# Cross-attention and feed-forward kernel on one core: how the first batch is prepared, with a quarter of the W2 permutation done by TensorE

## The chip, the core and the metric

The kernel runs on one core of one Trainium2 chip. The metric is the device time of one execution, in microseconds. Three runs of the kernel before took 599.48, 601.57 and 601.86 us: the median is 601.57 us. The profile comes from one more execution.

## What is computed

Four batches of 512 rows by 512 columns go through an attention-like product and a feed-forward layer, each with a residual:

```python
x = x + xattn(layernorm(x), ctx)     # both operands rounded to fp8 in blocks, then dequantised
x = x + ffn(layernorm(x), W1, W2, W3)
# xattn: einsum('emk,enk->emn', xq, wq); xq has a scale per row and 128 columns, wq one per 128x128 block
# ffn:   hidden = silu(x @ W1.T) * (x @ W3.T)        (H = 2048)
#        out    = fwht(hidden) @ W2.T                (a Hadamard transform over all 2048 columns)
```

## The kernel before, in words

There is no loop over tiles that a scheduler orders. Each engine has its own hand-written list of instructions, and semaphores tie the lists together. An engine takes its list strictly in order, so an instruction that waits holds everything behind it on that engine.

**Phases.** Per batch, a *gate phase* (`gate_phase`, L461) runs over 16 chunks `j` of 128 hidden columns: 12 matmuls for W1 into `ps_g` and 12 for W3 into `ps_u` (`project`, L452; fp16 high and low halves make three products for each of four column blocks). ScalarE applies silu (L679), VectorE multiplies (`hidden`, L1019), ScalarE and VectorE store the product as a high and a low half (`high_h`, L686; `hidden_low`, L1026). A *down phase* (`down_phase`, L491) then runs 48 matmuls for each of four row tiles against W2 (L507).

**The first batch** has work ahead of it and beside it:

- *W2 is transformed once* (the Hadamard transform is moved from the hidden values to W2). A 128x512 piece `t` (16 of them) is turned by four TensorE transposes (`turn_w2`, L388) into `ps_d`, copied by ScalarE (`stage_w2`, L570), multiplied by the 128x128 Hadamard matrix (`mix_w2`, L396), copied again (`store_w2`, L575). After each four pieces the block (one of four, `dc`, 1 MB) is written to DRAM (`write_mixed`, L579) and read back with its rows permuted (`read_first`, L584, on ScalarE's queue, `read_mixed`, L320, on SyncE's). Sixteen *folds* (`fold_w2`, L406) multiply it by the second Hadamard factor, and ScalarE puts each into place (`place_w2`, L592).
- *The rows are quantised* in eight units, four of the context and four of x (`quantise`, L882). VectorE scales a unit (L886), masks the exponent bits into `mb` (L889) and forms the rounding constant from them (L892). GpSimd adds and subtracts the constant (`round_tile`, L786 and L790). A DMA transpose turns the unit (`turn_q`, L303); TensorE multiplies the turned units (`product`, L436; `side_product`, L449, for row tile 2); VectorE (`add_product`, L947) or ScalarE and GpSimd (L603, L797) add the results to x.
- *The rows are normalised again* into z, split into a high and a low half, turned by TensorE (`turn_first_z`, L419) and copied into `zt`, mostly by ScalarE (`store_first_z`, L657; the last low half by VectorE, L984). The gate phase starts once `zt` and all places are done (L465 to L470).
- *W1 and W3* arrive in 16 pairs of 256 KB through a ring of four slots: load (L287), sum of squares on ScalarE (`norm_w13`, L612), a power-of-two scale on VectorE (L993), high half on ScalarE (L620), low half on VectorE (`low_w13`, L1006), DMA transpose (L294). SyncE's list alternates these (`refill_w13`, L323). In the first batch's gate phase, iteration `j` prepares pair `j + 3`, and the second batch's rows are quantised beside it.
- *The scaled halves of W2* (`high_w2` L671, `low_w2` L1031, 16 each) are made at the end of the first gate phase and the start of the first down phase.

In the other batches W1, W3 and W2 are ready, and TensorE's matmuls follow one another.

The lines that set the end of the preparation:

```python
pe.wait_ge(zt_stored, 2 * TI - 1)      # L466, first batch only
pe.wait_ge(last_stored, 1)
pe.wait_ge(side_scaled, KC)
pe.wait_ge(w2_placed, HC)
pe.wait_ge(g_used, main_before(1))
```

and the start of a down group: `hlo_done` of the first 15 chunks, and for chunk `c` the count `w2_lo_done` of `c + 1` (L502 to L504).

## Time and profile before

| what | value |
|---|---|
| median of 3 runs | 601.57 us |
| the profiled execution | 599.12 us |
| its span (first to last instruction) | 597.3 us |
| TensorE matmuls busy | 560.9 us (94%) |
| TensorE weight loads busy | 253.6 us (42%) |
| VectorE / ScalarE / GpSimd busy | 350.0 / 210.4 / 117.6 us |
| mean granted TensorE clock | 0.991 |
| packets of the 16 DMA engines | 49.91 MB, mean 84 GB/s |

The span begins with the first instruction and ends with the last one; the 1.8 us between span and time lie around it. A share over the whole span mixes four kinds of stretch: the preparation before the first matmul of a gate phase, the first gate phase, the first down phase, and the rest. They have to be read one by one.

### The profile page before, as it was taken

The page shows a single profiled execution, that of the slowest core. Times are in us where ns is not written, and L with a number is a line of the kernel's source. Part 1 is how long each engine was busy: PE and PEld are TensorE (multiplying, and loading weights), DVE is VectorE, ACT ScalarE, POOL GpSimd, SP SyncE. Part 2 cuts the span into 40 slices and gives each one's busy share as a digit, 9 for nine tenths or more (in the row PEclk, how much of TensorE's full clock was granted, in tenths as well). Part 3 has the DMA queues.
Part 4 walks back from the last instruction along what each step waited for, and adds up shares of the span by engine and source line. Part 5 has one row for each costly group of instructions (what it writes and reads, how often), then busy time and mean ns, then how long its engine had stood idle before and what let it go on. Part 6 is the DMA issues. An engine that isn't in the chain of part 4 may idle for free.

```text
span 597.3 us, 7107 instructions
## 1 busy us (share of the span) xinstructions
PE 560.9 (94%) x2530; PEld 253.6 (42%) x2530; DVE 350.0 (59%) x815; ACT 210.4 (35%) x389; POOL 117.6 (20%) x105
## 2 busy tenths in 40 slices
PE   2876899989999999999999999999999999999997
PEld 1432344433434444444444444444444444444443
DVE  6987689878788748776663167876751122222101
ACT  1766877897553211332221022332130122222000
POOL 1763513311106015430000034510000000000000
PEclk9898999998999999999999999999999999999999
DMA  8999967999201421210013031000022000000000
GB/s 283 289 205 312 328 141 169 213 236 232 60 1 34 100 89 35 66 41 2 0 20 86 19 99 26 19 18 2 0 50 74 19 0 2 1 0 1 18 19 35
DMA packets 87763, 49.91 MB, mean 84 GB/s; under 512 B 65712, under 2 KB 74160, under 8 KB 87472
## 3 DMA queue, kind: packets, MB, share of 16 engines
q1 hardware_dynamic: 79328, 44.22, 29.0%
q10 hardware_dynamic: 8400, 5.24, 3.3%
q8 instruction: 20, 0.33, 0.2%
q14 instruction: 15, 0.12, 0.1%
HBM read 25.33 MB, written 8.39 MB: 56 GB/s over the span
## 4 chain that ended last, share of the span: by engine, by line
PE 78%; DVE 6%; ACT 5%; DMA 5%; issue 2%; SPq 2%; POOL 0%; ACTq 0%; DVEq 0%
PE ps_d L507 24%; PE ps_g L456 24%; PE ps_u L456 23%; PE ps_g L396 2%; DVE wn L1006 2%; PE ps_x L436 2%; DMA h_lo<-w_mixed_dram 1%; PE ps_d L388 1%; DMA ring<-in_L_ffn_W_dram 1%; DMA w<-in_L_ffn_W_dram 1%; DMA w<-wn 1%; PE ps_u L406 1%; ACT wn L620 1%; DVE x_sb L947 1%; SPq L294 1%
## 5 line engine op out<-in xcount | busy, mean ns | idle before, releaser
L456 PE MATMUL ps_g<-zt,w 128*128 128x512 f16 x768 | 177.9, 382 | 4.4 <-DMA w<-wn 2.8
L456 PE MATMUL ps_u<-zt,w 128*128 128x512 f16 x768 | 176.2, 379 | 0.0
L507 PE MATMUL ps_d<-w2s,h_hi 128*128 128x512 f16 x512 | 152.2, 379 | 3.5 <-issue 1.8
L456 PEld LDWEIGHTS ps_g<-zt,w 128*128 128x128 f16 x768 | 75.4, 98 | 97.3 <-DMA w<-wn 3.8
L456 PEld LDWEIGHTS ps_u<-zt,w 128*128 128x128 f16 x768 | 75.0, 98 | 90.8 <-DVE ps_d L1019 0.8
L507 PE MATMUL ps_d<-w2s,h_lo 128*128 128x512 f16 x256 | 97.0, 379 | 0.0
L1019 DVE SCALAR_TENSOR_TENSOR ps_d<-hid,hid_sc,ps_u 128x512 f32<-128x512 f32 x64 | 48.1, 752 | 73.5 <-PE ps_u L456 60.0
L686 ACT CAST h_hi<-ps_d 128x512 f16<-128x512 f32 x64 | 37.4, 584 | 151.7 <-DVE ps_d L1019 151.7
L679 ACT ACTIVATE hid<-ps_g,silu_sc 128x512 f32<-128x512 f32 x64 | 43.7, 683 | 97.9 <-PE ps_g L456 97.9
L507 PEld LDWEIGHTS ps_d<-w2s,h_hi 128*128 128x128 f16 x512 | 49.5, 98 | 65.2 <-issue 5.3
L786 POOL TENSOR_TENSOR zb<-zb,mb 128x512 f32<-128x512 f32 x28 | 37.4, 1336 | 151.2 <-DVE mb L892 143.6
L1026 DVE TENSOR_TENSOR h_lo<-ps_d,h_hi 128x512 f16<-128x512 f32 x64 | 44.2, 690 | 37.9 <-ACT h_hi L686 37.9
L947 DVE SCALAR_TENSOR_TENSOR x_sb<-ps_x,coef,x_sb 128x128 f32<-128x128 f32 x224 | 61.1, 342 | 6.5 <-PE ps_x L436 6.3
L1066 DVE SCALAR_TENSOR_TENSOR x_sb<-ps_d,outmul,x_sb 128x512 f32<-128x512 f32 x16 | 11.9, 748 | 81.0 <-PE ps_d L507 81.0
L507 PEld LDWEIGHTS ps_d<-w2s,h_lo 128*128 128x128 f16 x256 | 25.0, 98 | 30.2
L790 POOL TENSOR_TENSOR qb<-zb,mb 128x512 f16<-128x512 f32 x28 | 36.2, 1294 | 3.8
L817 POOL TENSOR_TENSOR rs<-ve,half 128x1 f32<-128x1 f32 x16 | 9.6, 604 | 99.0 <-DVE ve L961 99.0
L436 PE MATMUL ps_x<-qt_ctx,qt_x 128*128 128x512 f16 x56 | 21.6, 389 | 4.3 <-DVE x_sb L947 4.3
L1006 DVE SCALAR_TENSOR_TENSOR wn<-ring,sc,wn 128x512 f16<-128x512 f32 x32 | 24.4, 802 | 1.0 <-ACT wn L620 0.8
L396 PE MATMUL ps_g<-h_lo,had 128*128 128x512 f32 x32 | 19.2, 684 | 3.3 <-ACT h_lo L570 3.3
L620 ACT ACTIVATE wn<-ring,sc 128x512 f16<-128x512 f32 x32 | 21.4, 716 | 1.3 <-DVE sc L987 1.3
L641 ACT ACTIVATE zb<-x_sb,nm,rs 128x512 f32<-128x512 f32 x12 | 9.7, 808 | 33.2 <-DVE nm L966 23.4
(106 smaller groups left out, 393.4 us busy)
## 6 DMA issues: line engine op xcount, KB each, us to landing
ring<-in_L_ffn_W_dram SPq DMA_DIRECT2D x32, 256.0 KB, 3.5
ctx_sb<-in_ctx_dram SPq DMA_DIRECT2D x16, 256.0 KB, 4.1
x_sb<-in_x_dram SPq DMA_DIRECT2D x16, 256.0 KB, 3.8
w<-in_L_ffn_W_dram SPq DMA_DIRECT2D x16, 256.0 KB, 6.8
out_dram<-x_sb SPq DMA_DIRECT2D x16, 256.0 KB, 2.0
w_mixed_dram<-h_hi ACTq DMA_DIRECT2D x2, 1024.0 KB, 5.9
w_mixed_dram<-w2s ACTq DMA_DIRECT2D x2, 1024.0 KB, 11.5
w<-w_mixed_dram SPq DMA_DIRECT2D x2, 1024.0 KB, 8.4
```

The costliest lines, as they stand in the source:

```text
L396: nc.tensor.matmul(ps_g[:, t % 2, :], had[:], stage[t % 2], start=True, stop=True).then_inc(w2_mixed, 1)
L436: nc.tensor.matmul(ps_x[:, n % 2, :], qt_x[:, kb, i * P:(i + 1) * P], qt_ctx[:, kb, :], start=True, stop=True).then_inc(g_ready, 1)
L456: last = nc.tensor.matmul(bank, w13[:, w, wt, j * P:(j + 1) * P], zt[:, z, :], start=n == 0, stop=n == 3 * KC - 1)
L507: last = nc.tensor.matmul(ps_d[:, i % 2, :], ht[:, at:at + P], cols(w2s_f16, (2 * c + s) * D, D), start=n == 0, stop=n == 3 * HC - 1)
L679: nc.scalar.activation(hid[:, j % 2, :], ps_g[:, j % 2, :], ACT.Silu, scale=cols(silu_sc, j, 1)).then_inc(silu_done, 1)
L686: nc.scalar.copy(cols(h_hi, j * S, S), ps_d[:, j % 2, :]).then_inc(hhi_done, 1)
L786: nc.gpsimd.tensor_tensor(v, v, mb[:, k, :], ALU.add).then_inc(pool_step, 1)
L790: nc.gpsimd.tensor_tensor(qb[:, u % 4, :], v, mb[:, k, :], ALU.subtract).then_inc(q_done, 1)
L947: last = nc.vector.scalar_tensor_tensor(out=y, in0=ps_x[:, n % 2, nb * P:(nb + 1) * P], scalar=cols(coef, (i * KC + kb) * TI + nb, 1), in1 ...
L1006: nc.vector.scalar_tensor_tensor(out=wn[:, s, D:2 * D], in0=ring[:, s, :], scalar=cols(sc13, j * 2 + w, 1), in1=wn[:, s, 0:D], op0=ALU.mul ...
L1019: nc.vector.scalar_tensor_tensor(out=ps_d[:, k, :], in0=hid[:, k, :], scalar=cols(hid_sc, j, 1), in1=ps_u[:, k, :], op0=ALU.mult, op1=ALU. ...
L1026: nc.vector.tensor_tensor(cols(h_lo, j * S, S), ps_d[:, j % 2, :], cols(h_hi, j * S, S), ALU.subtract).then_inc(hlo_done, 1)
```

## The change

Everything concerns the first batch and the preparation of W2.

- One W2 block of four (`dc` = 3; `AGAIN` is 3) no longer goes through DRAM. Its four pieces are mixed with the operands swapped, so the result lies the other way; four times four TensorE transposes of strided columns (`turn_again`) and a ScalarE copy (`stage_again`) give what the reading back gave. It is folded first, the three other blocks after it.
- In `quantise`, for the first batch, the masked exponents go to PSUM (`ps_u`) instead of `mb`, and the scale factors are read from PSUM (`ps_x`) instead of SBUF.
- SyncE issues the context turns between the last three pairs of W2 loads, and reads the first W2 block back between the x turns; ScalarE issues no read any more. The load of the third batch's context moves from the middle of the first gate phase to its end.
- The last four places and all low halves of `zt` move from ScalarE to VectorE (`place_late`, `store_low_z`).
- ScalarE normalises x in three portions, and squares the first W1/W3 pair between W2 pieces instead of after them.
- The scales of W2 are computed one chunk later in the gate phase, and the high and low halves of W2 follow in another order.

```diff
+    AGAIN = KC - 1
+    LATE = HC - 4
+    FOLDS = [(dc, n) for dc in range(AGAIN, KC) for n in range(4)] + [(dc, n) for dc in range(AGAIN) for n in range(4)]
+    NA = 4 * (KC - AGAIN)
...
-            for t in range(HC):
+            for t in range(10):
                 load_w2(t)
+            for u in range(TI):
+                turn_q(0, u)
+                if u < 3:
+                    load_w2(10 + 2 * u)
+                    load_w2(11 + 2 * u)
...
-            for u in range(NQ):
+            for u in range(TI, NQ):
                 turn_q(0, u)
-            read_mixed(1)
+                if u == TI + 1 and AGAIN > 2:
+                    read_mixed(0)
...
-                if j == 8:
-                    load_ctx(2)
                 if j in (9, 11, 13):
                     turn_q(1, TI + (j - 9) // 2)
+            load_ctx(2)
...
+            def turn_again(f):
+                if f < NA:
+                    dc, n = FOLDS[f]
+                    pe.wait_ge(w2_stored, 4 * dc + 4)
+                    pe.wait_ge(w2_staged, HC + f - 1)
+                    for k in range(4):
+                        last = nc.tensor.transpose(
+                            ps_d[:, f % 2, k * P:(k + 1) * P],
+                            y1[dc][:, 4 * n + k::HC], eye32[:])
+                    last.then_inc(w2_turned, 1)
...
             def fold_w2(f):
                 dc, n = FOLDS[f]
-                if n == 0:
+                if f < NA:
+                    pe.wait_ge(w2_staged, HC + f + 1)
+                elif n == 0:
                     pe.wait_ge(perm_in[dc], 16)
...
+            def stage_again(f):
+                if f < NA:
+                    stage_w2(HC + f)
...
-                if t == 3:
-                    for i in range(TI):
-                        normalise_x(0, i)
-                if t == 14:
-                    read_first()
+                if t == 4:
+                    normalise_x(0, 0)
+                    normalise_x(0, 1)
+                if t in (5, 6):
+                    normalise_x(0, t - 3)
+                if t in (13, 14):
+                    norm_w13(0, junk_first, (t - 13,))
...
-                nc.vector.tensor_scalar(mb[:, k, :].bitcast(I32), v.bitcast(I32), EXPONENT, None,
+                exponents = mb[:, k, :] if b else ps_u[:, 0, :]
+                if 0 < n < NQ:
+                    dve.wait_ge(v_done, n)
+                nc.vector.tensor_scalar(exponents.bitcast(I32), v.bitcast(I32), EXPONENT, None,
                                         ALU.bitwise_and).then_inc(dve_step, 1)
                 dve.wait_ge(dve_step, step.next())
-                nc.vector.tensor_scalar(mb[:, k, :], mb[:, k, :], LEAST_NORMAL, ROUNDER, ALU.max,
+                nc.vector.tensor_scalar(mb[:, k, :], exponents, LEAST_NORMAL, ROUNDER, ALU.max,
...
+            def store_low_z(i):
+                dve.wait_ge(zlo_turned, i + 1)
+                nc.vector.tensor_copy(zt[:, KC:2 * KC, i * P:(i + 1) * P], blocks(z_turn(ps_d, 1))).then_inc(zlo_stored, 1)
+
+            def place_late(f):
+                dc, n = FOLDS[f]
+                dve.wait_ge(w2_folded, f + 1)
+                nc.vector.tensor_copy(w2s[:, 4 * n + 2:4 * n + 6, dc * P:(dc + 1) * P],
+                                      blocks(ps_u[:, f % 2, :])).then_inc(late_placed, 1)
...
-                if j in (14, 15):
-                    low_w2(4 * j - 54)
-                    low_w2(4 * j - 53)
                 hidden(0, j)
...
-                if j >= 14:
-                    low_w2(4 * j - 52)
+                if j == 14:
+                    weight_scales()
+                if j == 15:
+                    low_w2(4)
                 hidden_low(0, j)
...
-                if j == 13:
-                    weight_scales()
-                    low_w2(0)
-                if j >= 13:
-                    low_w2(4 * j - 51)
+                if j == 14:
+                    for c in range(4):
+                        low_w2(c)
...
-            for c in range(10, HC):
+            for c in range(5, HC):
                 low_w2(c)
```

**How the order moves, first place.** TensorE, after the last W2 mix: `ps_x<-qt_ctx,qt_x` is a product, `ps_g<-qt_ctx,qt_x` a side product (row tile 2), `ps_u<-...,had` a fold, `ps_d<-eye,h_hi` a turn of `turn_again`; the brackets hold the semaphores waited for. Before:

```order
L436 MATMUL ps_x<-qt_ctx,qt_x 128x512 [waits q_in3,q_in0,q_in2,q_in1]
L436 MATMUL ps_x<-qt_ctx,qt_x 128x512
L436 MATMUL ps_x<-qt_ctx,qt_x 128x512 [waits g_used] x2
L406 MATMUL ps_u<-h_lo,had 128x512 [waits had2_done,perm_in0]
L436 MATMUL ps_x<-qt_ctx,qt_x 128x512 [waits g_used,q_in1]
L406 MATMUL ps_u<-h_lo,had 128x512
L436 MATMUL ps_x<-qt_ctx,qt_x 128x512 [waits g_used]
L449 MATMUL ps_g<-qt_ctx,qt_x 128x512 [waits w2_stored,q_in2]
```

With the change:

```order
L474 MATMUL ps_x<-qt_ctx,qt_x 128x512 [waits g_used]
L439 MATMUL ps_u<-h_lo,had 128x512 [waits v_done,had2_done,w2_staged]
L423 MATMUL ps_d<-eye,h_hi 128x128 [waits w2_staged,w2_stored]
L423 MATMUL ps_d<-eye,h_hi 128x128 x3
L474 MATMUL ps_x<-qt_ctx,qt_x 128x512 [waits g_used]
L439 MATMUL ps_u<-h_lo,had 128x512 [waits w2_staged]
L487 MATMUL ps_g<-qt_ctx,qt_x 128x512 [waits w2_stored,q_in2]
L423 MATMUL ps_d<-eye,h_hi 128x128 [waits w2_staged,w2_stored]
L423 MATMUL ps_d<-eye,h_hi 128x128 x3
L474 MATMUL ps_x<-qt_ctx,qt_x 128x512 [waits g_used,q_in1]
```

The first fold no longer waits for a block to come back from DRAM (`perm_in0`), and the first side product, which waits for the third x turn (`q_in2`), now stands ahead of the fifth product (the one with `q_in1`) and of the third fold.

**Second place.** VectorE, last lines before the first gate phase (`hid<-zb,hid` is a low half of z, `zt<-ps_d` a copy into `zt`, `w2s<-ps_u` a late place, `wn<-ring,sc,wn` a low half of W1 or W3). Before:

```order
L1006 SCALAR_TENSOR_TENSOR wn<-ring,sc,wn 128x512 x2
L966 TENSOR_SCALAR nm<-mv,rs 128x1
L978 TENSOR_SCALAR zb<-x_sb,mv,rs 128x512 x2
L972 TENSOR_TENSOR hid<-zb,hid 128x512 x2
L993 TENSOR_SCALAR tb<-sq 128x2
L987 TENSOR_SCALAR sc<-tb 128x2
L987 TENSOR_SCALAR silu_sc<-tb 128x1
L987 TENSOR_SCALAR hid_sc<-tb 128x1
L984 COPY zt<-ps_d 128x4x128
```

With the change:

```order
L1034 TENSOR_TENSOR hid<-zb,hid 128x512 [waits last_zs,zhi_done]
L1045 COPY zt<-ps_d 128x4x128 [waits zlo_turned]
L1050 COPY w2s<-ps_u 128x4x128 [waits w2_folded]
L1040 TENSOR_SCALAR zb<-x_sb,mv,rs 128x512 [waits first_zlo]
L1050 COPY w2s<-ps_u 128x4x128 [waits w2_folded]
L1034 TENSOR_TENSOR hid<-zb,hid 128x512 [waits last_zs,zhi_done]
L1045 COPY zt<-ps_d 128x4x128 [waits zlo_turned]
L1050 COPY w2s<-ps_u 128x4x128 [waits w2_folded] x2
L1045 COPY zt<-ps_d 128x4x128 [waits zlo_turned]
```

VectorE now holds seven more copies here, one `zt` copy further up; they were ScalarE's.

**Third place.** VectorE at the end of the first gate phase, chunks 14 and 15 (`ps_d<-hid,hid_sc,ps_u` is `hidden`, `h_lo<-ps_d,h_hi` is `hidden_low`, `w2s<-w2s,rowmul` is `low_w2`). Before:

```order
L1059 TENSOR_SCALAR outmul<-gpeaks,gs 128x1
L1031 SCALAR_TENSOR_TENSOR w2s<-w2s,rowmul 128x512 x4
L1019 SCALAR_TENSOR_TENSOR ps_d<-hid,hid_sc,ps_u 128x512
L1031 SCALAR_TENSOR_TENSOR w2s<-w2s,rowmul 128x512
L1026 TENSOR_TENSOR h_lo<-ps_d,h_hi 128x512
L1031 SCALAR_TENSOR_TENSOR w2s<-w2s,rowmul 128x512 x3
L1019 SCALAR_TENSOR_TENSOR ps_d<-hid,hid_sc,ps_u 128x512
L1031 SCALAR_TENSOR_TENSOR w2s<-w2s,rowmul 128x512
L1026 TENSOR_TENSOR h_lo<-ps_d,h_hi 128x512
L1031 SCALAR_TENSOR_TENSOR w2s<-w2s,rowmul 128x512 x7
```

With the change:

```order
L1126 TENSOR_SCALAR outmul<-gpeaks,gs 128x1
L1093 TENSOR_TENSOR h_lo<-ps_d,h_hi 128x512
L1098 SCALAR_TENSOR_TENSOR w2s<-w2s,rowmul 128x512 x4
L1086 SCALAR_TENSOR_TENSOR ps_d<-hid,hid_sc,ps_u 128x512
L1098 SCALAR_TENSOR_TENSOR w2s<-w2s,rowmul 128x512
L1093 TENSOR_TENSOR h_lo<-ps_d,h_hi 128x512
L1098 SCALAR_TENSOR_TENSOR w2s<-w2s,rowmul 128x512 x11
```

Chunk 14's product and its low half now come ahead of the first low halves of W2; five low halves of W2 instead of nine come ahead of chunk 15's low half.

## Rows read from the trace of the kernel before

**Rows 1.** Windows by stage: stretch, length; busy us (instructions) per engine; PEclk, DMA, GB/s

```profile
0.00:75.40 75.40, 49.99 (x178) 24.07 (x178) 57.44 (x140) 47.11 (x97) 37.66 (x34) 0.95 0.96 281
75.40:163.20 87.80, 84.92 (x384) 37.82 (x384) 73.85 (x177) 66.24 (x135) 19.86 (x17) 0.98 0.82 179
163.20:212.50 49.30, 45.78 (x209) 19.83 (x209) 37.82 (x100) 19.99 (x40) 10.98 (x11) 1.00 0.17 41
212.50:597.30 384.80, 380.20 (x1761) 171.90 (x1759) 180.86 (x399) 77.09 (x120) 49.06 (x43) 1.00 0.11 29
```

**Rows 2.** Timeline of VectorE, one quantised unit of x: start, us, engine, line, tiles

```profile
32.36 0.68 DVE L886 TENSOR_TENSOR w2s<-w2s,xinv 128x512 f32<-128x512 f32 x1
...
33.08 1.38 DVE L889 TENSOR_SCALAR mb<-w2s 128x512 int32<-128x512 int32 x1
...
35.80 0.68 DVE L886 TENSOR_TENSOR w2s<-w2s,xinv 128x512 f32<-128x512 f32 x1
```

**Rows 3.** Timeline of VectorE: the same step beside an idle GpSimd, and a step that reads PSUM

```profile
85.70 0.43 DVE L889 TENSOR_SCALAR mb<-zb 128x512 int32<-128x512 int32 x1
...
82.29 0.69 DVE L1026 TENSOR_TENSOR h_lo<-ps_d,h_hi 128x512 f16<-128x512 f32 x1 [0.26 <-ACT h_hi L686]
```

**Rows 4.** Timeline of GpSimd: first step of the first unit of x, both of the last

```profile
28.75 1.27 POOL L786 TENSOR_TENSOR hid<-hid,mb 128x512 f32<-128x512 f32 x1 [2.28 <-DVE mb L892]
...
39.38 1.26 POOL L786 TENSOR_TENSOR w2s<-w2s,mb 128x512 f32<-128x512 f32 x1 [0.36 <-DVE mb L892]
40.79 1.27 POOL L790 TENSOR_TENSOR qb<-w2s,mb 128x512 f16<-128x512 f32 x1
```

**Rows 5.** Third and fourth turn of x (issue), and all four: us from issue to landing

```profile
39.05 4.25 SPq L303 DMA_TRANSPOSE qt_x<-qb  x2
...
DMA to landing us min/median/max: 4.5/7.7/8.9
```

**Rows 6.** Timeline: first fold, fifth product's sums, end of the last row statistics

```profile
46.52 1.23 PE L406 MATMUL ps_u<-h_lo,had 128*128 128x512 f32 x2 [2.34 <-DMA h_lo<-w_mixed_dram]
...
48.22 1.13 DVE L947 SCALAR_TENSOR_TENSOR x_sb<-ps_x,coef,x_sb 128x128 f32<-128x128 f32 x4 [0.88 <-PE ps_x L436]
...
64.88 0.15 DVE L961 TENSOR_SCALAR ve<-mv 128x1 f32<-128x1 f32 x1
```

**Rows 7.** Waits of VectorE, 47 to 65.1 us: us in total, times, longest

```profile
DVE x_sb L947 <- PE ps_x L436: 2.5, 3, 1.0
DVE tb L993 <- ACT zt L612: 1.4, 1, 1.4
```

**Rows 8.** Windows, the tail of the preparation (columns as in rows 1)

```profile
65.10:75.40 10.30, 6.74 (x35) 2.76 (x33) 4.55 (x13) 10.21 (x22) 2.75 (x4) 1.00 1.04 293
```

**Rows 9.** Groups by line, 0 to 76 us: ScalarE's places (count, busy us, mean ns)

```profile
L592 ACT COPY w2s<-ps_u 128x512 f32<-128x512 f32 x16 | 9.3, 606 | 7.3 <-PE ps_u L406 7.3
```

**Rows 10.** Timeline of TensorE, first gate phase: first chunk, and the stall

```profile
75.44 2.75 PE L456 MATMUL ps_g<-zt,w 128*128 128x512 f16 x12 [1.58 <-ACT w2s L592]
78.03 2.75 PE L456 MATMUL ps_u<-zt,w 128*128 128x512 f16 x12
...
135.59 4.45 PE L456 MATMUL ps_g<-zt,w 128*128 128x512 f16 x12 [2.69 <-DMA w<-wn]
```

**Rows 11.** Chain of waits at the stall: the transfer that ends it (start, us)

```profile
129.77 5.77 DMA w<-wn
```

**Rows 12.** Timeline of VectorE: products of chunks 0 and 12

```profile
80.89 0.76 DVE L1019 SCALAR_TENSOR_TENSOR ps_d<-hid,hid_sc,ps_u 128x512 f32<-128x512 f32 x1 [1.37 <-PE ps_u L456]
...
149.00 0.75 DVE L1019 SCALAR_TENSOR_TENSOR ps_d<-hid,hid_sc,ps_u 128x512 f32<-128x512 f32 x1
```

**Rows 13.** Timeline, first down group: its first and last chunk, two low halves of W2

```profile
165.13 0.59 PE L507 MATMUL ps_d<-w2s,h_hi 128*128 128x512 f16 x2 [1.79 <-issue]
...
176.24 0.38 PE L507 MATMUL ps_d<-w2s,h_lo 128*128 128x512 f16 x1
...
173.32 1.41 DVE L1031 SCALAR_TENSOR_TENSOR w2s<-w2s,rowmul 128x512 f16<-128x512 f32 x2 [0.19 <-ACT w2s L671]
```

More of the change, by code:

```diff
@@ L167, in xattn_ffn @@
         z_in = [sem(f"z_in{k}") for k in range(2)]
-        perm_out = [sem(f"perm_out{dc}") for dc in range(KC)]
-        perm_in = [sem(f"perm_in{dc}") for dc in range(KC)]
+        perm_out = [sem(f"perm_out{dc}") for dc in range(AGAIN)]
+        perm_in = [sem(f"perm_in{dc}") for dc in range(AGAIN)]
         y_out = [sem(f"y_out{i}") for i in range(TI)]
@@ L395, in mix_w2 @@
                     pe.wait_ge(w2_stored, t - 1)
-                nc.tensor.matmul(ps_g[:, t % 2, :], had[:], stage[t % 2], start=True, stop=True).then_inc(w2_mixed, 1)
+                if t // 4 < AGAIN:
+                    last = nc.tensor.matmul(ps_g[:, t % 2, :], had[:], stage[t % 2], start=True, stop=True)
+                else:
+                    for k in range(4):
+                        last = nc.tensor.matmul(ps_g[:, t % 2, k * P:(k + 1) * P], cols(stage[t % 2], k * P, P), had[:],
+                                                start=True, stop=True)
+                last.then_inc(w2_mixed, 1)
+            def turn_again(f):
[3 more added lines that the diff above has]
+                    pe.wait_ge(w2_staged, HC + f - 1)
+                    for k in range(4):
+                        last = nc.tensor.transpose(
+                            ps_d[:, f % 2, k * P:(k + 1) * P],
+                            y1[dc][:, 4 * n + k::HC], eye32[:])
+                    last.then_inc(w2_turned, 1)
             def fold_w2(f):
                 dc, n = FOLDS[f]
-                if n == 0:
+                if f < NA:
+                    pe.wait_ge(w2_staged, HC + f + 1)
+                elif n == 0:
                     pe.wait_ge(perm_in[dc], 16)
@@ L433, in product @@
                 n = main_number(b, i, kb)
+                if b == 0 and g == 1:
+                    pe.wait_ge(v_done, NQ)
                 if n >= 2:
@@ L529, in _ @@
             mix_w2(HC - 1)
-            for g in range(4):
-                product(0, g)
-            fold_w2(0)
+            product(0, 0)
+            turn_again(0)
+            product(0, 1)
+            turn_again(1)
+            product(0, 2)
+            fold_w2(0)
+            turn_again(2)
+            product(0, 3)
+            fold_w2(1)
+            side_product(0, 0)
+            turn_again(3)
             product(0, 4)
-            fold_w2(1)
+            fold_w2(2)
+            turn_again(4)
+            side_product(0, 1)
             product(0, 5)
-            side_product(0, 0)
-            side_product(0, 1)
+            fold_w2(3)
+            turn_again(5)
+            side_product(0, 2)
             product(0, 6)
-            fold_w2(2)
+            side_product(0, 3)
             product(0, 7)
-            side_product(0, 2)
-            fold_w2(3)
+            fold_w2(4)
+            turn_again(6)
             product(0, 8)
-            side_product(0, 3)
-            for g in range(9, 12):
-                fold_w2(g - 5)
-                product(0, g)
-            for f in range(7, 10):
-                fold_w2(f)
-            turn_first_z(0)
+            fold_w2(5)
+            turn_again(7)
+            product(0, 9)
+            turn_first_z(0)
+            fold_w2(6)
+            product(0, 10)
+            fold_w2(7)
+            product(0, 11)
+            fold_w2(8)
+            fold_w2(9)
             fold_w2(10)
+            turn_first_z(1)
             fold_w2(11)
-            turn_first_z(1)
             fold_w2(12)
@@ L605, in scale_side, with norm_w13 @@
                 last.then_inc(side_scaled, 1)
-            def norm_w13(j, junk):
-                for w in range(2):
+            def norm_w13(j, junk, ws=(0, 1)):
+                for w in ws:
                     act.wait_ge(w_in[slot(j, w)], nth(j))
@@ L654, in store_first_z @@
             def store_first_z(i):
[L655 to L658 removed]
+                act.wait_ge(zhi_turned, i + 1)
+                nc.scalar.copy(zt[:, 0:KC, i * P:(i + 1) * P], blocks(z_turn(ps_d, 0))).then_inc(zt_stored, 1)
             def square_w2(m):
[L661 removed]
+                act.wait_ge(w2_placed, LATE)
+                act.wait_ge(late_placed, HC - LATE)
                 if m:
@@ L739, in _ @@
                     square_w2(j - 2)
[L740 to L742 removed]
                 if j == 15:
[L744 to L746 removed]
+                    for c in (4, 5):
+                        high_w2(c)
                 high_h(0, j)
@@ L826, in _ @@
             root_z(0, 0)
-            for kb in range(KC):
-                add_side(0, kb)
+            add_side(0, 0)
+            add_side(0, 1)
+            first_z(0, True)
+            add_side(0, 2)
             root_z(0, 1)
-            first_z(0, True)
+            add_side(0, 3)
+            root_z(0, 2)
             first_z(1, True)
-            root_z(0, 2)
             root_z(0, 3)
```

185 lines of the change are left out of this document (91 added, 94 removed).

## Prediction

> **What bounds the kernel now.** I read the windows by stage first, because the shares of the whole span hide the stages. Four stretches stand there [rows 1]: a preparation of 75.4 us, the first gate phase of 87.8, the first down phase of 49.3, and 384.8 us in which TensorE is busy for 380.2. The reader is to see that the last stretch has nothing to give (the change does not touch it) and that the first three each hold some time in which TensorE stands still. Whatever ends earlier there ends the kernel earlier by the same amount, since TensorE binds all that follows. The profiled execution took 599.12 us, 2.45 below the median of 601.57; I form the sum against the execution and give the forecast as the median plus the sum. A difference under 0.5% (3.0 us) I count as no change, which is about what a measurement of this kernel can tell.
>
> The timelines come second. In the quantising, VectorE's unit begins every 3.44 us (32.36 to 35.80) and its masking step takes 1.38 us [rows 2]; the same step takes 0.43 us where GpSimd is idle [rows 3]. GpSimd needs 2.68 us for its two steps and then stands for 0.36 us until VectorE is done [rows 4]. So in this stretch each engine slows the other, and VectorE, not GpSimd, sets the pitch. Then come TensorE's first fold, which waits 2.34 us for a block of W2 from DRAM, the fifth product's sums at 48.22, and the last row statistics, which end at 65.03 [rows 6]. In these 16.8 us VectorE waits 3.0: 1.6 for TensorE (2.5 in the row, less the 0.88 just ahead of 48.22) and 1.4 for ScalarE [rows 6, 7]. In the tail of 10.3 us ScalarE is busy for 10.21 and VectorE for 4.55 [rows 8]: ScalarE binds. In the gate phase a half chunk takes 2.59 us (75.44 to 78.03), and at 135.59 TensorE has waited 2.69 us for a turned pair, after which the next 12 matmuls take 4.45 instead of 2.75 [rows 10]; the turn itself took 5.77 us [rows 11].
>
> **The change part by part.**
>
> *Quantising through PSUM.* The masked exponents and the factors go to PSUM. No row before shows the masking step with a PSUM result beside GpSimd. From below it costs 0.43 us; the neighbour that reads PSUM takes 0.69 [rows 3]; from above it costs what it cost, 1.38. I take 0.70, since the result or the operand lies in PSUM as in that row. A unit is then 0.68 + 0.70 + 0.70, about 2.1 us, below GpSimd's 2.68, so GpSimd sets the pitch. The start moves too: the first unit of x came to GpSimd at 28.75, after a wait of 2.28 for VectorE [rows 4]. The last portion of x is now normalised three W2 pieces later, while VectorE needs 1.3 us less for a unit; I put this start at 29.5. Four units of 2.7 us end the last rounding at 40.3; it ended at 42.06 [rows 4]. The third unit of x is rounded at 37.6 and its turn issued at 38.0, against 39.05 [rows 5].
> The Trainium skill, "VectorE: DVE Perf Modes", section "Why PSUM operands drop a tier", has a rule that speaks against this edit: any PSUM operand holds fp32 work to the 1x rate. By row 0.43 the unit would take 1.55 us, by that rule about 2.1. Both lie under 2.68, so only the last unit moves, by some 0.5 us: the sum would be −6.9 instead of −6.4.
>
> *One W2 block stays on TensorE.* It adds 16 small swapped multiplications in place of four, 32 fp32 transposes of 128 columns and eight ScalarE copies of about 0.6 us (as a place, [rows 9]), and takes away a write and a read of 1 MB. The first fold need not wait the 2.34 us. But TensorE's list now has the first side product, which waits for the third x turn, ahead of the fifth product. With the turn issued at 38.0 and the longest landing of 8.9 us [rows 5] it comes at 46.9; the fifth product's sums then start at 48.0 instead of 48.22: almost nothing won here. The last W2 loads, queued behind the context turns, go out when the third context unit is rounded, by my estimate at 24, and the pieces come up for turning near 33.5; a landing as long as the longest turn's, 8.9, hides them. If the third turn lands in the shortest time of 4.5 us, the sums start near 44.6, where the first four sums bind.
>
> *From the fifth sums to the last statistics.* The list of VectorE holds the same work as before, 16.8 − 3.0, or 13.8 us. The waits should go, since TensorE no longer waits for DRAM and ScalarE's squares stand earlier; I leave 0.5 for what remains of them. The statistics then end at 48.0 + 13.8 + 0.5 = 62.3 instead of 65.0: −2.7.
>
> *The tail.* Four places of 0.6 us [rows 9] and three low copies (some 0.5 each, one place's price from above) leave ScalarE: 3.9 us. They land on VectorE, whose 4.55 becomes 8.4; with 0.6 us for hand-overs I take 9.0 instead of 10.4: −1.4. **Preparation: −4.1**, the gate phase starting near 71.3. Bounds: −7.5 (early landing, 3.4 more), −2.3 (tail unchanged and the waits partly kept).
>
> *Gate phase.* The load of the third batch's context ran beside the turn of 5.77 us [rows 11]; it is moved to the end. If the turn comes in time, 2.69 us and the slow 1.7 (4.45 − 2.75) are won, 4.4 together. But VectorE's products pace 68.1 us over 12 chunks (80.89 to 149.00) [rows 12], 5.68 a chunk, against 5.18 for TensorE. It falls 6.0 us behind in that time. Two buffers let TensorE run ahead by 3 × 2.59 less a product's 0.75, that is 7.0. So from chunk 13 on every further step of VectorE stalls TensorE, and part of the 4.4 comes back there. I take −1.6, with 0 and −4.4 as ends, nearer to nothing because the lag uses nearly all of the slack.
>
> *Down phase.* Before, four low halves of W2, which wait for W2's peaks, stand ahead of chunk 14's product, and the first group starts 1.79 us late; it ends at 176.46, 13.3 after the gate phase [rows 13]. Pure matmuls would take 48 × 0.216, 10.4 us. Now it starts at once, but 11 of 16 low halves are made from 3.1 us on, after chunk 15's low half; at 0.70 [rows 13] and 0.1 between, the last is there at 11.9 and the group ends at 12.55: −0.7. Ends: 0 and −2.
>
> Sum: −4.1 − 1.6 − 0.7 = −6.4. Against the profiled execution 592.7, against the median **595** us.
>
> **The rivals.**
>
> *Rival 1, more is won.* The third turn lands in 4.5 us, the gate stall goes for good: −7.5 − 4.4 − 0.7 = −12.6, or 589 us. For it: turns do land in 4.5 us [rows 5], and DMA has one block less to carry. Against it: three of four landings were slower, and VectorE's pace.
>
> *Rival 2, nothing much happens.* GpSimd still slows a step with only one operand in SBUF, and the pitch stays 3.44; VectorE, with seven more copies, binds the tail as ScalarE did; the gate stall reappears two chunks later. Preparation −2.3, gate 0: 599 us. For it: GpSimd's steps are slowed as well (its 2.68 is the undisturbed value). Against it: the factor three between 1.38 and 0.43.
>
> *Rival 3, slower.* The first down group needs low half c for chunk c from c = 5 on, and these come at 0.8 us while three matmuls take 0.65. TensorE then pauses at each of 11 chunks; after the pause at 135.59 it ran 12 matmuls in 4.45 us, near half speed (1.2 GHz instead of 2.4) [rows 10]. If the whole group ran so, 48 × 0.216 = 10.4 us are lost against −5.7 won elsewhere: 606 us. It decides once over 27 of the 48 matmuls (5.7/0.216) run at half clock. For it: the pauses are certain. Against it: the group before also waited in places, within 13.3 us, and its granted clock was 1.00 in that stage [rows 1].
> [...]
>
> **How the numbers follow.** Forecast 0.60, rival 1 0.16, rival 2 0.15, rival 3 0.09. Faster than by 3.0 us are the forecast but for 0.02 of it, rival 1, and 0.02 of rival 2: 0.76. Within 3.0 us: 0.13 and 0.02, 0.15. Slower: rival 3, 0.09. The range goes from 587 (rival 1 with 2 us more) to 600.5 (rival 2 with its start late by 1.5 us), which leaves out rival 3 and the far ends of the others. The forecast's own range is 591 to 598.
>
> **What would show it.** Right: steps to and from PSUM at 0.7 us with none at 1.38 among the first batch's, and a pitch near 2.7; the first side product near 47; the gate phase's first matmul near 71.3; a gate phase of about 86.2 us with its waits at chunks 13 to 15 on VectorE; a down group without the wait of 1.79 and with short pauses from chunk 5. Wrong: masking steps that still take over 1 us, a turn landing later than 15 us after issue (it would pass the fifth sums by 5 us), TensorE waiting on a VectorE copy at the gate's start after 75, a W2 piece waiting for its load, or a granted clock under 0.8 in the first down group.

## The result, and the profile after

The changed kernel took 593.42 us (median of 4 runs, 592.47 to 594.49) against 601.06 us for the kernel before: ratio 0.9875, 95% interval 0.9849 to 0.9901. The forecast was 595.0, in a range from 587.0 to 600.5. The profiled execution is 6.6 us shorter than the one of before (span 590.7 against 597.3); the sum had said 6.4.

The windows by stage of the changed kernel (stretch, length, busy us and instructions of PE, PEld, DVE, ACT, POOL, then PEclk, DMA share, GB/s) answer to [rows 1], and the last line to [rows 8]:

```profile
0.00:71.90 71.90, 50.51 (x218) 27.89 (x219) 59.33 (x144) 44.93 (x93) 36.24 (x34) 0.98 0.89 255
71.90:158.00 86.10, 84.24 (x387) 37.25 (x388) 75.78 (x181) 67.27 (x136) 19.85 (x17) 1.00 0.86 191
158.00:206.00 48.00, 45.83 (x208) 19.39 (x207) 37.12 (x99) 19.63 (x38) 10.96 (x11) 1.00 0.18 42
206.00:590.70 384.70, 380.02 (x1760) 171.82 (x1758) 180.90 (x399) 77.02 (x120) 48.97 (x43) 1.00 0.11 29
...
62.60:71.90 9.30, 7.08 (x36) 3.15 (x35) 8.29 (x18) 5.98 (x13) 1.86 (x2) 1.00 0.74 148
```

The last stage has kept its length. In the tail VectorE now has 8.29 us of work and ScalarE 5.98; before it was 4.55 and 10.21.

The timeline of the changed kernel (start, us, engine, line, tiles; in brackets the idle time ahead and what ended it), in the order of the argument: the quantising steps, SyncE's issues of the turns of x and of the read between them, the third turn's way from issue to landing (this one line from the chain of waits: start, us, what), the first side product, the fifth product's sums and the end of the last statistics.

```profile
32.95 0.69 DVE L948 TENSOR_SCALAR ps_u<-w2s 128x512 int32<-128x512 int32 x1
33.67 0.69 DVE L951 TENSOR_SCALAR mb<-ps_u 128x512 f32<-128x512 f32 x1
...
36.27 1.28 POOL L843 TENSOR_TENSOR qb<-w2s,mb 128x512 f16<-128x512 f32 x1
37.58 1.27 POOL L839 TENSOR_TENSOR w2s<-w2s,mb 128x512 f32<-128x512 f32 x1
...
32.21 4.45 SPq L310 DMA_TRANSPOSE qt_x<-qb  x2
36.71 1.56 SPq L327 DMA_DIRECT2D h_lo<-w_mixed_dram  x1
38.32 3.40 SPq L310 DMA_TRANSPOSE qt_x<-qb  x2
...
38.32 7.16 DMA qt_x<-qb
...
45.52 0.39 PE L487 MATMUL ps_g<-qt_ctx,qt_x 128*128 128x512 f16 x1 [1.82 <-DMA qt_x<-qb]
...
46.61 1.13 DVE L1007 SCALAR_TENSOR_TENSOR x_sb<-ps_x,coef,x_sb 128x128 f32<-128x128 f32 x4 [1.47 <-PE ps_x L474]
...
62.45 0.15 DVE L1021 TENSOR_SCALAR ve<-mv 128x1 f32<-128x1 f32 x1
```

The steps through PSUM take 0.69 us beside GpSimd, and GpSimd no longer waits for VectorE (its first step took 1.26 after a wait of 0.36 in [rows 4]). The third unit of x is rounded at 37.55, but its turn is issued at 38.32: SyncE was in the read of a W2 block for 1.56 us. The turn then takes 7.16 us to land, at 45.48; the block that was read ahead of it had landed at 44.34. TensorE waits 1.82 us for that turn, where it waited 2.34 for the block from DRAM [rows 6].

The timeline of TensorE in the changed kernel: the gate phase's first half chunk, its two longest waits, the first matmul of the down phase:

```profile
71.92 2.75 PE L494 MATMUL ps_g<-zt,w 128*128 128x512 f16 x12 [0.93 <-DVE zt L1045]
...
137.73 2.76 PE L494 MATMUL ps_u<-zt,w 128*128 128x512 f16 x12 [0.70 <-DMA w<-wn]
...
152.35 2.76 PE L494 MATMUL ps_g<-zt,w 128*128 128x512 f16 x12 [0.99 <-DMA w<-wn]
...
157.54 0.59 PE L546 MATMUL ps_d<-w2s,h_hi 128*128 128x512 f16 x2
```

One wait of 2.69 us with a slow half chunk behind it [rows 10] has become two short ones at full speed, and the wait of 1.79 us ahead of the down phase [rows 13] is gone. The first group ends at 169.77. The terms, forecast and measured between the same points:

| term | forecast | measured |
|---|---|---|
| fifth sums start (48.22 before) | −0.2 | −1.6 |
| from there to the last statistics (16.8) | −2.5 | −0.8 |
| tail to the gate's first matmul (10.4) | −1.4 | −1.1 |
| gate phase (87.9) | −1.6 | −2.3 |
| end of the gate phase to the end of the first group | −0.7 | −0.9 |
| sum of the terms | −6.4 | −6.7 |
| after the first group | none | +0.1 |

The second term was to save 2.5 and saved 0.8. The 3.0 us of waits did go (0.2 are left), but 2.0 us of slower steps came. These lines of the timeline show them: VectorE's low half of the first W1/W3 pair and a step on two columns, beside GpSimd's work on z and row tile 2.

```profile
52.42 2.30 DVE L1073 SCALAR_TENSOR_TENSOR wn<-ring,sc,wn 128x512 f16<-128x512 f32 x2
54.65 1.23 DVE L1060 TENSOR_SCALAR tb<-sq 128x2 int32<-128x2 int32 x1
...
52.62 1.56 POOL L861 TENSOR_TENSOR hid<-zb,hid 128x512 f16<-128x512 f32 x1
54.14 1.71 POOL L850 TENSOR_TENSOR x_sb<-x_sb,mb 128x512 f32<-128x512 f32 x1
```

The same two steps take 1.40 and 0.16 us in the tail of this trace (at 64.15 and 71.74). GpSimd's work on z (L861) stood behind all of row tile 2 before; the change moves its first part up, so that it and the rest of row tile 2 fall into VectorE's work.

### The profile page after: what moved, and what is told of

It is laid out like the page before. It is cut to its first block, busy times and chain, and to the rows that moved or that the text cites. A ratio compares the mean times of both kernels' runs of the same rounds, so it can differ in the third digit from the quotient of the medians.

```text
span 590.7 us, 7209 instructions
## 1 busy us (share of the span) xinstructions
PE 560.6 (95%) x2570; PEld 256.3 (43%) x2570; DVE 353.1 (60%) x822; ACT 208.8 (35%) x386; POOL 116.0 (20%) x105
## 4 chain that ended last, share of the span: by engine, by line
PE 72%; DVE 11%; DMA 5%; ACT 4%; issue 3%; SPq 2%; POOL 2%; ACTq 0%; POOLq 0%; DVEq 0%
PE ps_d L546 24%; PE ps_g L494 22%; PE ps_u L494 21%; DVE wn L1073 3%; DMA ring<-in_L_ffn_W_dram 2%; PE ps_x L474 2%; DVE x_sb L1007 1%; DMA qt_x<-qb 1%; DMA w<-in_L_ffn_W_dram 1%; SPq L301 1%; DVE h_lo L1093 1%; PE ps_g L409 1%; DVE ps_d L1086 1%; PE ps_u L439 1%; PE ps_d L400 1%
## 5 line engine op out<-in xcount | busy, mean ns | idle before, releaser
L1073 DVE SCALAR_TENSOR_TENSOR wn<-ring,sc,wn 128x512 f16<-128x512 f32 x32 | 25.7, 843 | 0.9 <-ACT wn L671 0.7
L1034 DVE TENSOR_TENSOR hid<-zb,hid 128x512 f16<-128x512 f32 x14 | 9.7, 689 | 16.2 <-ACT hid L694 15.2
```

The lines of the kernel that those rows point to most:

```text
L1073: nc.vector.scalar_tensor_tensor(out=wn[:, s, D:2 * D], in0=ring[:, s, :], scalar=cols(sc13, j * 2 + w, 1), in1=wn[:, s, 0:D], op0=ALU.mul ...
```

## The experiments

Two limits first. The kernel before, measured again beside these runs, gave medians from 599.88 to 602.85 us, so ratios are compared, not times. And traces with the same preparation lists (the changed kernel, the second, third and eighth run) start the gate phase at 71.92, 71.63, 74.06 and 72.32: one trace cannot show 1 us there. From the gate's first matmul to the down phase's first, the changed kernel and the six runs that touch neither that stage nor the W2 blocks nor the tail's division took 85.3 to 86.1 us, and their first group 12.1 to 12.6.

**The exponents in SBUF again.**

```diff
-                exponents = mb[:, k, :] if b else ps_u[:, 0, :]
+                exponents = mb[:, k, :]
```

(and the factors read from `cmax` and `xinv`).

> The changed kernel with the exponents of the first batch kept in SBUF again, and the factors too; all else as changed. Theory (quantising sets the start of the third turn of x and the first sums): the masking steps beside GpSimd take 1.38 us again, the pitch of a unit of x is about 3.4 us instead of 2.7, the third unit is rounded some 2 us later, the fifth product's sums start 1 to 2.5 us later than 46.6, and the gate phase starts at 73.2 to 74.5 instead of 71.9; time 594.5 to 596. Rival (TensorE and ScalarE with the 16 pieces of W2, which end at 38.8, set the start and the quantising is hidden beside them): the steps slow down, but the gate phase starts within 0.5 us of 71.9 and the time is 593.4 within 1 us.

Ratio 0.9847 (0.9821 to 0.9873): not slower. Its timeline has the slow steps and the pitch of 3.4 us back, and the fifth sums no later (the line `DMA qt_x<-qb` is again from the chain of waits):

```profile
32.59 1.38 DVE L948 TENSOR_SCALAR mb<-w2s 128x512 int32<-128x512 int32 x1
...
36.87 1.53 POOL L843 TENSOR_TENSOR qb<-w2s,mb 128x512 f16<-128x512 f32 x1
...
38.43 4.70 SPq L310 DMA_TRANSPOSE qt_x<-qb  x2
...
38.43 6.37 DMA qt_x<-qb
...
45.94 1.13 DVE L1007 SCALAR_TENSOR_TENSOR x_sb<-ps_x,coef,x_sb 128x128 f32<-128x128 f32 x4
```

The third unit is rounded at 38.40 instead of 37.55, but its turn leaves at 38.43 instead of 38.32: SyncE's list had held it in the changed kernel. The rival is right that this edit is hidden, but not for the W2 pieces alone. Here the turn leaves 0.02 us after its data and still lands at 44.80, 1.2 us behind the block that was read ahead of it (43.63); in the changed kernel it landed 1.1 us behind it. The traces show the same in all nine runs with this order (the changed kernel and the runs up to the ninth, without the one with two blocks): the third turn was issued between 37.15 and 39.22 and landed 0.2 to 1.2 us behind the block. The earliest issue (37.15, with the late places on ScalarE) landed at 45.39, as late as the changed kernel's. So the transfer of the block, and not only SyncE's list, hides the faster quantising.

**The context's load in the middle of the gate phase.**

```diff
+                if j == 8:
+                    load_ctx(2)
...
-            load_ctx(2)
```

> The changed kernel with the load of the third batch's context back in the middle of the first gate phase. Theory (that load slows the turn of a W1/W3 pair that TensorE waits for): the stall near chunk 10 or 11 comes back, with the half clock behind it; from the gate's first matmul to the down phase's first it takes 87 to 88.5 us instead of 85.6; time 595 to 596.5. Rival (VectorE's pace makes the pairs late, wherever the load stands): 85.6 within 0.5 us and the time unchanged.

Ratio 0.9882 (0.9855 to 0.9909), 86.36 us from gate to down. The timeline has a wait of 1.95 us back at chunk 11, but without the half clock:

```profile
130.72 2.76 PE L495 MATMUL ps_g<-zt,w 128*128 128x512 f16 x12 [1.95 <-DMA w<-wn]
```

This is 0.3 us above the spread of the other traces and below what the theory asked for. A pair late by 1.95 us there lengthened the phase by 0.7 us against the changed kernel's, whose wait of 0.70 us at chunk 12 is gone in return. The slow half chunk of 1.7 us, which this run did not have either, is the larger part of the 2.3 us won in the gate phase. Why it ran slow once was not settled.

**The order of W2's halves as before.**

```diff
-                if j == 14:
-                    weight_scales()
...
+                if j == 13:
+                    weight_scales()
+                    low_w2(0)
+                if j >= 13:
+                    low_w2(4 * j - 51)
```

(with the rest of that order, on ScalarE too).

> The changed kernel with the scales of W2 and the order of its high and low halves as before (scales at chunk 13, nine low halves ahead of chunk 15's). Theory: the first down group starts 1.5 to 2 us after the gate phase and then takes 11.3 instead of 12.2 us, so the down phase ends about 1 us later: time 594 to 595. Rival (both orders wait for the same last low half of W2): the later start is won back in the group, the end moves by less than 0.3 us.

Ratio 0.9907 (0.9874 to 0.9940). The timeline:

```profile
74.06 2.75 PE L494 MATMUL ps_g<-zt,w 128*128 128x512 f16 x12 [1.02 <-DVE zt L1051]
...
155.77 0.15 DVE L1121 TENSOR_SCALAR gs<-gpeaks 128x1 int32<-128x1 int32 x1 [1.91 <-POOL gpeaks L901]
...
160.35 0.75 DVE L1092 SCALAR_TENSOR_TENSOR ps_d<-hid,hid_sc,ps_u 128x512 f32<-128x512 f32 x1
...
162.74 0.59 PE L546 MATMUL ps_d<-w2s,h_hi 128*128 128x512 f16 x2 [2.95 <-issue]
```

The peaks are used 81.7 us after the gate's start, the gate phase is 2.2 us shorter than before, and so the wait for chunk 14's product grows from 1.79 to 2.95. From the end of the gate phase to the end of the group it takes 15.0 us (2.95 + 12.04) instead of 12.2. Before the change it was 13.1, so 1.9 of the 2.2 us won in the gate phase are given back: in this trace the new order is worth 2.8 us. Part of that is the clock: after the wait of 2.95 us the granted clock was 1.00 to 163.3, 0.50 from 165.0 to 166.5, and 1.00 again from 167.0. The theory's place is right, its size (1 us) too small. The ratios, whose intervals overlap, do not show it, and this gate phase started 2.1 us late for no reason in the edit.

**The late places and low copies on ScalarE again** (`LATE = HC`, `store_first_z` copies both halves).

> The changed kernel with the last four places and the first three low halves of zt on ScalarE again. Theory (the tail is bound by ScalarE's work, 3.9 us of which went to VectorE): from the last row statistics to the gate's first matmul it takes 10.3 to 11 us instead of 9.3, the gate phase starts at 73 to 73.6, time 594.5 to 595.5. Rival (VectorE binds the tail as ScalarE did, so the handover is worth nothing): within 0.4 us of 71.9, or earlier.

Ratio 0.9877 (0.9839 to 0.9915), inconclusive by times. The tail took 10.1 us from the last statistics at 62.5, 0.8 more, which is a little under the theory's 10.3 to 11, and the first half chunk then ran near half speed:

```profile
72.64 4.39 PE L494 MATMUL ps_g<-zt,w 128*128 128x512 f16 x12 [2.18 <-ACT zt L707]
```

**All four W2 blocks through DRAM.**

```diff
-    AGAIN = KC - 1
+    AGAIN = KC
...
+            write_mixed(3)
```

(six products and two side products ahead of the first fold, no `turn_again`, no `stage_again`).

> The changed kernel with all four W2 blocks through DRAM; products and side products stand ahead of the first fold, ScalarE has no copies of turned pieces. Theory (the block on TensorE only takes away a wait that has other cover; the third turn of x and VectorE's sums set the pace): the fifth sums start within 0.7 us of 46.6, and the gate phase starts 0 to 1.2 us later than 71.9, the more so as one block more is written and read beside the turns; time 593.4 to 594.8. Rival (the round trip through DRAM was what bound the preparation): the first folds come after 45 and hold the places and the tail, the gate phase starts 2.3 us later or more; time over 595.5.

Ratio 0.9965 (0.9946 to 0.9984): the only undone part whose interval lies clear of the changed kernel's, 0.9% or 5 us. The time is the rival's, over 595.5 us, but its reason shows only in part. The run's profiled execution (595.92) is the fastest of ten, so the trace shows only part of the loss, 3.4 us: the fifth sums start 0.9 us later, from there to the last statistics it takes 1.0 more, the preparation ends at 73.81, 1.9 later, and gate to down takes 87.1 us, 1.5 more. The first fold comes at 46.94, but no fold waits for a block from DRAM. ScalarE stands for the first W1 pair:

```profile
35.13 0.63 ACT L653 ACTIVATE h_lo<-ring 128x512 f16<-128x512 f32 x1 [1.48 <-DMA ring<-in_L_ffn_W_dram]
```

How the loss divides between DRAM traffic, order and that wait stays open, since the edit also moves products.

**Two blocks turned again** (`AGAIN = KC - 2`).

> The changed kernel with two W2 blocks instead of one turned again by TensorE. Theory: four more pieces cost ScalarE four copies of 0.6 us and TensorE 16 transposes and 16 small multiplications, which lie partly beside VectorE's sums: gate phase 0 to 1.5 us later than 71.9, time 593.5 to 595. Rival (each block kept out of DRAM shortens the preparation): gate phase 0.5 to 2 us earlier, time 591.5 to 593.

Ratio 0.9935 (0.9894 to 0.9976). The gate phase starts at 71.68, but gate to down takes 87.7 us, with more waits for turned pairs (3.5 us in all instead of 1.7). There is no second gain of this kind, as the theory said; but its place, a later gate phase, is not where this trace loses. Here no read stands between the turns, and the third turn lands 2.4 us after its issue.

**Fifth and sixth product ahead of the first side product.**

```diff
-            side_product(0, 0)
             turn_again(3)
             product(0, 4)
             fold_w2(2)
+            product(0, 5)
+            side_product(0, 0)
             turn_again(4)
             side_product(0, 1)
-            product(0, 5)
```

> The changed kernel with the fifth and sixth product ahead of the first side product in TensorE's list, so that they no longer wait behind the third turn of x. Theory (that wait of 1.5 us is the last one on VectorE's chain of sums): the fifth sums start near 45.1, the last statistics end near 61.1 instead of 62.6, and the gate phase starts near 70.5; time 592. Rival (ScalarE's or GpSimd's work on row tile 2 sets the tail): the sums start earlier, but the gate phase starts within 0.4 us of 71.9.

Ratio 0.9922 (0.9892 to 0.9953), not better. The first sums came late (41.33) in this trace, the fifth without a wait at 46.65, and the wait, 1.61 us, moved to the seventh. The order on TensorE does not cure it; the turn itself is late (it landed at 46.49).

**One unit of the second batch after chunk 13.**

```diff
-                if j in (7, 9, 11):
+                if j in (7, 9, 13):
```

(and GpSimd reduces the peaks ahead of rounding it).

> The changed kernel with one of the second batch's units of x quantised after chunk 13 instead of after chunk 11, where no W1/W3 pair is left to prepare; GpSimd reduces the peaks ahead of rounding it. Theory (VectorE's pace in the gate phase makes the last pairs late): the waits of 0.7 and 1.0 us for turned pairs at chunks 12 and 15 become one of 0.7 or none, 85.6 becomes 84.6; time 592.5. Rival (the transfers set the pairs' time, VectorE has room): the waits stay, 85.6 within 0.3.

Ratio 0.9905 (0.9880 to 0.9929). Gate to down takes 84.9 us, the lowest of all, and the wait of 0.99 us at chunk 15 is gone: VectorE's pace does make the pairs late. But the unit now stands ahead of the low halves of W2, and the first group takes 13.8 us. So the gain is given back.

**The normalising in one block again** (`if t == 3`, all four).

> The changed kernel with the four normalisations of x in one block after W2 piece 3 again, all else as changed. New theory (two paths of nearly equal length meet at the fifth sums: the 16 W2 pieces, after which the first four sums and the row statistics take 5.8 us, and the quantising with the third turn of x): TensorE stands still for over 2 us at piece 3, the pieces end and the first sums start 1.5 to 2.5 us later than 38.8 and 39.2, but the third turn leaves 1 to 2 us earlier, so the fifth sums start within 0.8 us of 46.6 and the time is within 1.5 us of 593.4. First theory (quantising sets the start, earlier normalising helps): fifth sums 1 to 2 us earlier, time 591.5 to 592.5. Rival (the pieces alone set the start): fifth sums and gate phase 1.5 to 2.5 us later, time 595 to 596.

Ratio 0.9915 (0.9898 to 0.9932), fifth sums 1.6 us later. The time falls nearest the rival's, but its reason fails in the timeline:

```profile
34.88 1.28 POOL L841 TENSOR_TENSOR qb<-w2s,mb 128x512 f16<-128x512 f32 x1
...
37.59 1.59 SPq L327 DMA_DIRECT2D h_lo<-w_mixed_dram  x1
39.22 3.80 SPq L310 DMA_TRANSPOSE qt_x<-qb  x2
...
47.16 0.39 PE L487 MATMUL ps_g<-qt_ctx,qt_x 128*128 128x512 f16 x1 [1.74 <-DMA qt_x<-qb]
```

The first sums do start 1.7 us later (40.96), but the fifth still wait for the third turn. Its unit is rounded at 36.16, 1.4 us earlier than in the changed kernel, and the turn leaves 0.9 later, 3.1 us after its data. SyncE's list held it, and it landed at 47.11, 1.0 us behind the block read ahead of it.

**The read behind the third turn, the first W1/W3 pair ahead of the fourth context turn.**

```diff
             for u in range(TI):
+                if u == 3:
+                    for w in range(2):
+                        load_w13(0, w)
                 turn_q(0, u)
...
-                if u == TI + 1 and AGAIN > 2:
+                if u == TI + 2 and AGAIN > 2:
```

> The changed kernel with two moves in SyncE's list: the first pair of W1 and W3 is loaded ahead of the fourth context turn, and the first W2 block is read back after the third turn of x instead of ahead of it. Theory (ScalarE's squares between the W2 pieces sometimes wait up to 1.5 us for that pair, and the issue of the read holds the third turn back by 0.8 us): no wait of ScalarE for the pair, first sums at 39.2 or earlier, third turn issued at 37.6 instead of 38.3, fifth sums 0.5 to 1.3 us earlier than 46.6, gate phase 0.5 to 1.3 us earlier; time 592 to 593, with less spread. Rival (the transfers share the DMA engines, so an order at the issue shifts the wait to the folds): fifth sums earlier, but the first fold of a block from DRAM waits and the gate phase starts within 0.4 us of 71.9.

Ratio 0.9866 (0.9849 to 0.9883), span 589.5. The timeline:

```profile
32.05 7.14 SPq L310 DMA_TRANSPOSE qt_x<-qb  x3
39.24 0.58 SPq L327 DMA_DIRECT2D h_lo<-w_mixed_dram  x1
...
43.39 0.38 PE L488 MATMUL ps_g<-qt_ctx,qt_x 128*128 128x512 f16 x1
...
44.91 2.16 DVE L1008 SCALAR_TENSOR_TENSOR x_sb<-ps_x,coef,x_sb 128x128 f32<-128x128 f32 x8
...
70.65 2.75 PE L495 MATMUL ps_g<-zt,w 128*128 128x512 f16 x12 [0.93 <-DVE zt L1046]
```

The side product no longer waits, the fifth sums follow the first row statistics at 44.91 without a gap, 1.7 us earlier, and the gate phase starts at 70.65. The turn is issued at 37.39, 0.9 us earlier, but lands at 42.44, 3.0 us earlier: the larger part of the gain is in its transfer, which now stands ahead of the block's, and not in SyncE's list. The theory's numbers hold by this trace; the ratios, 0.9866 and 0.9875, are too near to show it, and the last run below, with the same two moves, starts its gate phase at 71.58. ScalarE does not wait for the pair, in this trace or in the two below; of the ten with the old order six showed waits of 0.5 to 1.5 us.

**VectorE's sums together, third row tile spread,** on top of the run before.

```diff
-            low_w13(0)
-            scales_w13(1)
             for g in range(8, 12):
                 add_product(0, g)
...
             y_stats(0, 3)
+            low_w13(0)
+            scales_w13(1)
+            y_stats(0, 2)
...
-    FIRST_DOWN_MAIN = ((), (1, 3, 5, 7, 9, 11, 13, 15), (1, 3, 5, 7), ())
+    FIRST_DOWN_MAIN = ((), (1, 3, 5, 7, 9, 11, 13, 15), (1, 3, 7, 9), ())
```

(and GpSimd's work on the second row tile of z ahead of its third root).

> As the run before this, and besides: VectorE's low half of the first W1/W3 pair and the scales of the second stand behind the last sums instead of between them (there they took 2.3 and 1.2 us instead of 1.4 and 0.2, beside GpSimd's work), GpSimd's steps on z follow in that order, and the third product row tile of the second down group is spread by two chunks where TensorE waited 1.34 us for VectorE. Theory (these 2 us lie on VectorE's chain, and that wait is not hidden): the last statistics end 1.2 to 2 us earlier than in the run before, the gate phase starts as much earlier unless a turned pair is now late for it, the wait in the down phase goes; time 589.5 to 591. Rival (GpSimd's row tile 2 or the turned first pair takes its place): the gate phase starts no earlier, only the 1.3 us of the down phase are won: 591.5.

Ratio 0.9860 (0.9843 to 0.9876). The last statistics end at 59.9, but VectorE then stands for GpSimd's root, now behind its work on z, and the gate phase starts at 71.36. The rival is right:

```profile
63.18 0.21 DVE L1027 TENSOR_SCALAR nm<-mv,rs 128x1 f32<-128x1 f32 x1 [2.96 <-POOL rs L871]
```

**The two gains together:** the two moves of SyncE and the spread alone.

> The run with the two moves in SyncE's list, and of the last run only the third product row tile spread by two chunks; VectorE's and GpSimd's lists in the preparation as in the changed kernel. Theory (the two gains are apart: 1.3 us in the preparation, 1.3 us in the first down phase): gate phase starts near 70.7, no wait of 1.3 us for VectorE's sums in the down phase, time 590 to 591. Rival (the sums that come later make the second batch's z late for its gate phase): the wait turns up at the start of the second gate phase, time 591.5 to 592.5.

590.72 us (590.37 to 592.35), ratio 0.9845 (0.9828 to 0.9862), the fastest median measured here, though its interval still touches the changed kernel's. From the down phase's first matmul to the second gate phase it takes 46.9 us instead of 48.3, and no wait stands at that start: the 1.3 us of the down phase are won. The other gain is not in this trace, where the expectation had the gate phase near 70.7:

```profile
33.00 6.64 SPq L310 DMA_TRANSPOSE qt_x<-qb  x3
39.68 0.58 SPq L327 DMA_DIRECT2D h_lo<-w_mixed_dram  x1
...
44.33 0.38 PE L488 MATMUL ps_g<-qt_ctx,qt_x 128*128 128x512 f16 x1
...
45.86 2.16 DVE L1008 SCALAR_TENSOR_TENSOR x_sb<-ps_x,coef,x_sb 128x128 f32<-128x128 f32 x8
...
71.58 2.75 PE L495 MATMUL ps_g<-zt,w 128*128 128x512 f16 x12 [0.94 <-DVE zt L1046]
```

The third turn, the last of the three in the first line, is issued at 38.35, as in the changed kernel (38.32), and lands at 42.52 instead of 45.48: with the block's transfer behind it, 3.0 us earlier at the same time of issue. The side product does not wait. But the first sums start at 40.03 instead of 39.09 in the run with the two moves alone, so the fifth start at 45.86 and the gate phase at 71.58. In both runs the fifth sums follow 5.8 us after the first; in the changed kernel and the three runs with its preparation lists it was 5.9 to 7.4. That the moves bring the gate phase forward is therefore not shown.

## Why the prediction was right, and where its reasons were wrong

The time and the sign came out, and the sum within 0.2 us of the profiled execution. That closeness is in part luck: the fifth sums started 1.4 us earlier than forecast (46.6 for 48.0), because the third turn landed after 7.2 us and not after 8.9, and the work from there to the last statistics took 1.7 us longer than forecast (16.0 for 14.3). The two misses cancel. The reasons divide so.

- **Quantising through PSUM: the wrong step.** The price of 0.70 us was right (0.69); the rule of the Trainium skill, "VectorE: DVE Perf Modes", section "Why PSUM operands drop a tier", agrees (0.43 from SBUF to SBUF). The pitch of 2.7 us and the third unit's rounding (37.55 for 37.6) came as forecast. But "VectorE, not GpSimd, sets the pitch" is true of the quantising alone; that the quantising then sets the third turn was wrong. Without the edit the turn leaves 0.1 us later and lands 0.7 us earlier. The forecast costed the read of the W2 block, which the change puts ahead of that turn, at nothing. In nine traces the turn landed 0.2 to 1.2 us behind that block, whenever it was issued; with the block behind it, it landed 3.0 us earlier at the same time of issue (38.35 and 38.32). Whether quantising through PSUM is worth something in that order was not run. Whether the block's transfer held the turn by its place in the queue or by its share of the DMA engines stays open.
- **The block on TensorE** was listed as "almost nothing won here" at the fifth sums. Undone, with its order, it costs some 5 us (0.0090 of 600). The forecast had its gain in the next term, the waits of 3.0 us, which was too narrow: of the 3.4 us that the trace of the undone part shows, 1.0 lie there, 0.9 before it and 1.5 in the gate phase. The prediction's count of its work was twice too high: the trace has 16 transposes and four more ScalarE copies (20 for 16), not 32 and eight. The sum used no term of these.
- **From the fifth sums to the statistics** the term of −2.5 was −0.8: the work was taken as unchanged, but 2.0 us of it slowed beside GpSimd's steps, which the change moves forward.
- **The tail** gave −1.1 for −1.4; undoing it made the tail 0.8 us longer in its trace, and its ratio shows nothing.
- **The gate phase** gave −2.3 for −1.6. VectorE's pace as the limit is borne out (the eighth run); the load of the context is worth at most 0.7 us by its trace.
- **The down phase:** −0.9 for −0.7, by the mechanism told, with short pauses and a granted clock of 1.00. Rival 3 did not occur. The term was mis-sized in another sense: by one trace the order keeps 2.8 us once the gate phase is shorter.
- **The first W1/W3 pair's squares between W2 pieces** brought a wait that the forecast did not have, in six of ten traces.

## What to carry to other kernels

When a step is made faster, look at what its result still has to pass. Here it was a transfer: behind a read of 1 MB a small turn landed when the read had landed, whether it was issued early or late, and the time of issue alone would have misled. When a step of one engine is moved ahead, look at what the other engine does at that moment. Undo the parts of a change one by one even where the forecast was right: here the part with the clearest local effect had none on the time.

## What the runs showed of the hardware

- A VectorE step on 128x512 fp32 from SBUF to SBUF takes 0.43 us alone and 1.38 beside GpSimd; with its result or its operand in PSUM it takes 0.69 beside GpSimd, and GpSimd's first step of a unit, up to 1.66 before, takes at most 1.32. Not expected was that a step on two columns goes from 0.16 to 1.23 us; it ends at 55.88, just after the GpSimd step beside it (55.85). The Trainium skill, "SBUF — State Buffer", section "SBUF: two separate sides", says that GpSimd and some of VectorE's instructions take a shared pair of ports by an exclusive lock for a whole instruction; these numbers agree.
- The read of 1 MB between the second and the third turn of x held SyncE for 0.66 to 1.59 us in nine traces; reads after the third turn took 0.43 to 0.69, once 1.56. The third turn, issued behind that read, took 6.3 to 8.8 us to land in these nine traces, and 2.4 to 6.0 in the four in which no read stood between the turns.
- After a wait of 2.18 us 12 matmuls took 4.39 us, near half speed: the granted clock, 1.00 before the wait, was 0.50 from 74.0 to 77.0 (the level of 1.2 GHz) and 1.00 from there to 80.0. After a wait of 1.95 us in another run they took 2.76, at 1.00.
